# Convolution and decays of a state-space tail moved to TensorE, half of the expert mixture to GpSimd, keys negated

**Trace summary.** How to read it: one execution, slowest core, us unless ns; L and a number is a source line. 1 busy time by engine, 2 the same in 40 slices (tenths; PEclk the granted TensorE clock), 3 DMA queues, 4 the chain that set the end, 5 groups by cost and what they waited for, 6 DMA issues and landing times.

```text
span 219.0 us, 4330 instructions; the slowest of 8 cores (216.2 to 219.0 us)
## 1 busy us (share of the span) xinstructions
PE 196.1 (90%) x1500; PEld 128.3 (59%) x1500; DVE 148.8 (68%) x429; ACT 125.9 (58%) x290; POOL 47.3 (22%) x53
## 2 busy tenths in 40 slices
PE   5999999976969999999998997799998999999862
PEld 2656555545747686775654665576585544474551
DVE  2594956676687387887875655546576379989963
ACT  3246305339946558557559949845477684963380
POOL 2037150003343000124424302341000000035100
PEclk9999859995899999999999999999999999999975
DMA  6942499610000000212410200000000000000001
GB/s 132 301 187 96 148 331 299 203 36 0 3 0 6 1 0 3 96 40 102 119 75 10 49 3 3 0 3 1 1 3 0 0 0 0 0 0 3 3 0 48
DMA packets 5157, 12.63 MB, mean 58 GB/s; under 512 B 880, under 2 KB 1424, under 8 KB 4880
## 3 DMA queue, kind: packets, MB, share of 16 engines
q1 hardware_dynamic: 5136, 12.36, 18.0%
HBM read 6.82 MB, written 0.26 MB: 32 GB/s over the span
## 4 chain that ended last, share of the span: by engine, by line
PE 59%; DVE 25%; issue 6%; DMA 3%; ACT 3%; POOL 1%; SPq 1%; DVEq 1%; ACTq 0%
DVE MS L1295 5%; PE bank L582 5%; PE quad L636 4%; PE bank L414 4%; PE bank L673 4%; PE bank L479 3%; PE bank L555 3%; DMA MS<-tables 3%; PE bank L494 3%; PE quad L658 3%; DVE heads L1585 3%; PE bank L436 3%; PE bank L437 3%; PE bank L512 2%; DVE nmax L1392 2%
## 5 line engine op out<-in xcount | busy, mean ns | idle before, releaser
L1635 POOL TENSOR_TENSOR QK<-QK,swapped 128x512 f32<-128x512 f32 x16 | 20.4, 1288 | 53.4 <-DMA swapped<-sines 53.4
L1000 ACT ACTIVATE MS<-MS,fnm 128x128 f32<-128x128 f32 x64 | 24.9, 390 | 9.4 <-DVE fnm L1303 8.6
L1661 POOL TENSOR_TENSOR MS<-MS,frs 128x512 f32<-128x512 f32 x16 | 16.7, 1041 | 53.7 <-DVE frs L1306 53.7
L1295 DVE CUSTOM_DVE_ANT_0 MS<-bank,W,qn 128x128 f32<-128x128 f32 x64 | 18.6, 348 | 9.3 <-PE bank L494 7.9
L1392 DVE TENSOR_REDUCE nmax<-quad 128x4 f32<-128x1024 f32 x16 | 18.8, 1219 | 3.2 <-PE quad L636 3.0
L962 ACT ACTIVATE squares<-bank 128x512 f32<-128x512 f32 x16 | 9.6, 598 | 17.5 <-DVE sines L1262 17.3
L1073 ACT ACTIVATE PT<-quad 128x1024 f32<-128x1024 f32 x16 | 15.5, 1017 | 4.4 <-PE quad L658 3.8
L494 PE MATMUL bank<-QK 64*64 64x64 f32 (+2 forms) x256 | 14.6, 285 | 3.2 <-DVEq L1302 3.2
L414 PE MATMUL bank<-W 128*128 128x256 f32 x48 | 15.8, 427 | 1.3 <-ACTq L965 0.8
L494 PEld LDWEIGHTS bank<-QK 64*64 64x64 f32 (+1 forms) x256 | 10.6, 156 | 8.0 <-issue 5.5
L512 PE MATMUL bank<-W,MS 128*128 128x128 f32 x64 | 11.0, 297 | 4.4 <-DVEq L1302 1.8
(11 more groups left out here) (217 smaller groups left out, 426.9 us busy)
## 6 DMA issues: line engine op xcount, KB each, us to landing
swapped<-sines SPq DMA_DIRECT2D x32, 128.0 KB, 2.1
W<-w SPq DMA_DIRECT2D x1, 1562.0 KB, 15.6
W<-w SPq DMA_DIRECT2D x1, 1561.5 KB, 9.6
V<-V SPq DMA_DIRECT2D x8, 128.0 KB, 2.4
W<-w SPq DMA_DIRECT2D x1, 793.5 KB, 4.8
W<-w SPq DMA_DIRECT2D x1, 594.5 KB, 9.7
W<-w SPq DMA_DIRECT2D x1, 544.0 KB, 8.7
W<-w SPq DMA_DIRECT2D x2, 256.0 KB, 6.6
```

The lines of the kernel that those rows point to most:

```text
L1000: m = A(P, P, ACT.Exp, bias=pair_rows(fnm, b, s)[:, i:i + 1], accum_out=pair_rows(fsum, b, s)[:, i:i + 1])
L1295: dve.tensor_tensor_reduce(pair(MS, b, s)[:, c], t[:, a:a + 128], wt("band")[:, i % 2 * 128:i % 2 * 128 + 128], qn[:, 2 * b + i % 2, h:h + ...
L1635: gp.tensor_tensor(QK[:, p, :, tokens(b)], QK[:, p, :, tokens(b)], swapped[:, b, k % NSIN, :, :], ALU.add)\
L1661: gp.tensor_tensor(P, P, pair_rows(frs, b, s - 1).unsqueeze(2).to_broadcast([128, 4, 128]), ALU.mult)\
```

**Starting point.**

| what | value |
| --- | --- |
| median of three runs | 220.76 us |
| profiled execution | 220.79 us |
| its span, slowest core | 219.0 us |
| TensorE busy over the span | 196.1 us (90%) |
| VectorE, ScalarE, GpSimd busy | 148.8, 125.9, 47.3 us |
| last mixture step ends, VectorE | 210.5 us |
| VectorE, from 168 us on: 8 passes of the convolution | 6.1 us |
| 16 scans | 8.6 us |
| 16 mixture instructions | 8.6 us |
| like instruction on VectorE, 128x128 | 0.22 us |

**Task.**

```python
xn = layernorm(x)
s = latent_attention(xn)                 # 16 heads of 8
g = silu(local_transformer(xn))          # 2 layers: l2-normed q and k, rotary, windowed softmax, gelu MLP
x = x + s * g
xn = layernorm(x)
# s: mamba
z, xBC, dt = split(xn @ in_proj_w.T)     # 256, 512, 4
xBC = silu(causal_conv4(xBC, conv_w) + conv_b)
xs, B, C = split(xBC)                    # 256, 128, 128
dt = softplus(dt + dt_bias); dA = exp(-dt * exp(A_log))
S_t = dA_t * S_(t-1) + (xs_t * dt_t) B_t # 4 heads of 64
y = S_t C_t + D * xs
y = rmsnorm(y * silu(z)) * norm_w
s = xn + y @ out_proj_w.T
# g: mixture of 8 experts, 2 kept for each sequence
gates = softmax(top2(mean_t(xn) @ gate_w.T + gate_b))
g = silu(sum_e gates[e] * gelu(xn @ expert_w[e].T + expert_b[e]))
out = x + s * g
```

**Patch.** All four channel blocks are convolved on TensorE, four passes each with weights that GpSimd prepares, and ScalarE applies bias and silu from PSUM. The decays no longer come from scans: VectorE multiplies a triangle of ones by a head's log decays, TensorE sums them with another triangle into PSUM, and ScalarE exponentiates the 384 columns; the product with B and C is written in place. VectorE mixes the experts of the first sequence, GpSimd those of the second, with two instructions for each expert. In the local attention the key norms and the mask change sign, so that the scores are the negated ones: a minimum replaces the maximum and its negation, and the exponential has scale -1 and waits for one minimum at a time. The order of the tail's steps is new.

```diff
 C_STEPS = [
-    ("c_dt", 0), ("c_expert", 0), ("c_expert", 1), ("c_dt", 1), ("c_conv", 0), ("c_conv", 1), ("c_conv_bc",),
...
+    ("c_dt", 0), ("c_conv", 2), ("c_expert", 0), ("c_expert", 1), ("c_soft", 0), ("c_soft", 1), ("c_soft", 2),
+    ("c_soft", 3), ("c_soft", 4), ("c_expert", 2), ("c_expert", 3), ("c_dt", 1), ("c_gates",), ("c_conv", 3),
+    ("c_expert", 4), ("c_soft", 5), ("c_soft", 6), ("c_soft", 7), ("c_soft", 8), ("c_soft", 9), ("c_soft", 10),
+    ("c_mix", 0), ("c_soft", 11), ("c_soft", 12), ("c_expert", 5), ("c_conv", 0), ("c_soft", 13), ("c_tri", 0),
+    ("c_conv", 1), ("c_tri", 1), ("c_z",), ("c_mix", 1), ("c_mix", 2), ("c_tri", 2), ("c_tri", 3), ("c_decay", 0),
+    ("c_mix", 3), ("c_decay", 1), ("c_tri", 4), ("c_decay", 2), ("c_rows",), ("c_weight", 0), ("c_mix", 4),
+    ("c_mix", 5), ("c_tri", 5), ("c_decay", 3), ("c_decay", 4), ("c_tri", 6), ("c_tri", 7), ("c_state", 0),
+    ("c_state", 1), ("c_decay", 5), ("c_weight", 1), ("c_weight", 2), ("c_decay", 6), ("c_decay", 7), ("c_state", 2),
+    ("c_weight", 3), ("c_state", 3), ("c_weight", 4), ("c_expert", 6), ("c_weight", 5), ("c_state", 4),
+    ("c_state", 5), ("c_state", 6), ("c_y", 0), ("c_squares", 0), ("c_state", 7), ("c_y", 1), ("c_weight", 6),
+    ("c_weight", 7), ("c_mix", 6), ("c_mix", 7), ("c_expert", 7), ("c_out", 0), ("c_squares", 1), ("c_gate",),
+    ("c_end", 0), ("c_rstd",), ("c_end", 1), ("c_out", 1),
 ]
...
             def c_conv(j):
-                if j == 0:
...
+                pe.wait_ge(S["conv_weights"], XBC)
+                pe.wait_ge(*bank_free(("m_xbc", j)))
+                t, full = bank_to_fill(("m_xbc", j))
+                for k in range(TAPS):
+                    m = mm(rows2(t[:, :]), conv_w[:, j, k, :], cxp[:, :, k:k + SEQ], start=(k == 0),
+                           stop=(k == TAPS - 1))
+                m.then_inc(full, 1)
...
-            def c_decay(k):
...
+            def c_decay(n):
+                bb, h = n // MH, n % MH
+                pe.wait_ge(S["later"], n + 1)
+                pe.wait_ge(*bank_free(("m_dA", n)))
+                t, full = bank_to_fill(("m_dA", n))
+                mm(t[:, 0:256], later[:, n, 0, :], tri, start=True, stop=False)
+                mm(t[:, 128:256], dt_dA[:, 2 * bb + 1, h:h + 1].to_broadcast([128, 128]), tri[:, 0:128], start=False,
+                   stop=True)
+                mm(t[:, 256:384], later[:, n, 1, :], tri[:, 0:128], start=True, stop=True).then_inc(full, 1)
...
             def f_exps(l, b, s):
                 log_exp()
-                act.wait_ge(S["f_negmax", b], 5 * (l * FP + s + 1))
                 for i in range(4):
+                    act.wait_ge(S["f_negmax", b], 4 * (l * FP + s) + i + 1)
                     P = pair(MS, b, s)[:, i * 128:i * 128 + 128]
-                    m = A(P, P, ACT.Exp, bias=pair_rows(fnm, b, s)[:, i:i + 1],
+                    m = A(P, P, ACT.Exp, scale=-1.0, bias=pair_rows(fnm, b, s)[:, i:i + 1],
                           accum_out=pair_rows(fsum, b, s)[:, i:i + 1])
...
+            def c_conv(j):
+                table_of(ACT.Silu)
+                act.wait_ge(*bank_filled(("m_xbc", j)))
+                t, free = bank_to_read(("m_xbc", j))
+                A(cs[:, j, :], t[:, :], ACT.Silu, bias=col("cb", j)).then_inc(S["conv_silu"], 1)
+                k = conv_order.index(j)
+                act.wait_ge(S["conv_silu"], k + 1)
+                act.sem_inc(free, 1)
+            def c_decay(n):
+                bb, h = n // MH, n % MH
                 log_exp()
-                act.wait_ge(S["dt_a"], 1)
-                A(dt_dA, dt_dA, ACT.Exp).then_inc(S["dA"], 1)
+                act.wait_ge(*bank_filled(("m_dA", n)))
+                t, free = bank_to_read(("m_dA", n))
+                A(dec[bb][:, h, :], t[:, 0:384], ACT.Exp, scale=-1.0).then_inc(S["decay"], 1)
+                act.wait_ge(S["decay"], n + 1)
+                act.sem_inc(free, 1)
+            def c_z():
                 table_of(ACT.Silu)
-                for i, j in enumerate(range(XCONV, XBC)):
...
                         t, a = both[i // 2][0], s % 2 * SW + i % 2 * 128
                         dve.tensor_tensor_reduce(pair(MS, b, s)[:, c], t[:, a:a + 128],
                                                  wt("band")[:, i % 2 * 128:i % 2 * 128 + 128],
-                                                 qn[:, 2 * b + i % 2, h:h + 1], -3.0e38, ALU.add, ALU.max,
-                                                 pair_rows(fmx, b, s)[:, i:i + 1]).then_inc(S["f_negmax", b], 1)
-                    dve.wait_ge(S["f_negmax", b], 5 * k + 4)
+                                                 qn[:, 2 * b + i % 2, h:h + 1], 3.0e38, ALU.add, ALU.min,
+                                                 pair_rows(fnm, b, s)[:, i:i + 1]).then_inc(S["f_negmax", b], 1)
                     if s % 2 == 1:
+                        dve.wait_ge(S["f_negmax", b], 4 * k + 4)
                         for _, free in both:
                             dve.sem_inc(free, 1)
-                    TS(pair_rows(fnm, b, s), pair_rows(fmx, b, s), -1.0, None, ALU.mult).then_inc(S["f_negmax", b], 1)
...
+            def c_tri(n):
+                bb, h = n // MH, n % MH
+                dve.wait_ge(S["dt_a"], 1)
+                for i in range(2):
+                    m = TS(later[:, n, i, :], tri[:, 0:128], 1.0, dt_dA[:, 2 * bb + i, h:h + 1], ALU.add, ALU.mult)
+                m.then_inc(S["later"], 1)
...
-            def c_decay(k):
...
             def c_mix(e):
                 if e == 0:
-                    dve.wait_ge(S["gates"], NB)
+                    dve.wait_ge(S["gates"], 1)
                 dve.wait_ge(S["expert"], e + 1)
                 if e > 0:
                     dve.wait_ge(S["mixed"], e)
-                for bb in range(NB):
...
+                a = rows2(eg[e])[:, 0, :]
+                if e == 0:
+                    m = TS(mix[:, 0, :], a, gt[:, 0, e:e + 1], None, ALU.mult)
+                else:
+                    m = STT(out=mix[:, 0, :], in0=a, scalar=gt[:, 0, e:e + 1], in1=mix[:, 0, :], op0=ALU.mult,
+                            op1=ALU.add)
                 m.then_inc(S["mixed"], 1)
...
             def c_weights():
                 gp.wait_ge(weights("inp"), 16)
-                for i, j in enumerate(range(XCONV, XBC)):
+                for j in range(XBC):
                     rows = W[:, place["inp"][0] + DI + j * 128:place["inp"][0] + DI + j * 128 + 128]
-                    gp.tensor_tensor(conv_w[:, i, :, :], conv_w[:, i, :, :],
+                    gp.tensor_tensor(conv_w[:, j, :, :], conv_w[:, j, :, :],
                                      rows.unsqueeze(1).to_broadcast([128, TAPS, 128]), ALU.mult)\
                         .then_inc(S["conv_weights"], 1)
...
+            def c_mix(e):
+                gp.wait_ge(S["gates"], NB)
+                gp.wait_ge(S["expert"], e + 1)
+                a, share = rows2(eg[e])[:, 1, :], gt[:, 1, e:e + 1].to_broadcast([128, SEQ])
+                if e == 0:
+                    gp.tensor_tensor(mix[:, 1, :], a, share, ALU.mult).then_inc(S["mixed_pool"], 1)
+                    return
+                gp.tensor_tensor(a, a, share, ALU.mult).then_inc(S["shared"], 1)
+                gp.wait_ge(S["shared"], e)
+                gp.wait_ge(S["mixed_pool"], e)
+                gp.tensor_tensor(mix[:, 1, :], a, mix[:, 1, :], ALU.add).then_inc(S["mixed_pool"], 1)
...
+    put("tri", np.concatenate([-1.0 * (r[:, None] <= r[None, :]), np.full((128, 128), -1.0)], 1))
     put("center", np.eye(128) - 1.0 / D)
-    r = np.arange(128)
     for j in range(2):
-        put(f"pick{j}", (r[:, None] % QN_ROWS == 2 * j + r[None, :] // 64) * 1.0)
+        put(f"pick{j}", (r[:, None] % QN_ROWS == 2 * j + r[None, :] // 64) * -1.0)
         put(f"heads{j}", (2 * j + r[:, None] // 64 == np.arange(QN_ROWS)[None, :]) * 1.0)
     gap0 = r[:, None] - r[None, :]
     key1 = 128 + r[None, :] - np.where((r[:, None] < WIN) & (r[None, :] >= WIN), 2 * WIN, 0)
     gap = np.concatenate([gap0, 128 + r[:, None] - key1], 1)
-    put("band", np.where((gap < 0) | (gap > WIN), -1e30, 0.0))
+    put("band", np.where((gap < 0) | (gap > WIN), 1e30, 0.0))
```

More of the change, by code:

```diff
@@ L70, in layout @@
     parts = [
-        [("ident", 128), ("zeros", 128), ("qs", 2), ("ks", 2)],
+        [("ident", 128), ("qs", 2), ("ks", 2)],
         [(f"fqk0_{p}", 256) for p in range(2)],
@@ L80, in layout @@
         [("wl", 32), ("wq", PLANES * 128), ("wk", PLANES * 128), ("wv", 128), ("bq", PLANES), ("bl", 1)],
-        [("mean", 128), ("center", 128), ("wo", 128), ("bo", 1)],
+        [("mean", 128), ("center", 128), ("wo", 128), ("bo", 1), ("tri", SEQ)],
     ]
@@ L89, in layout @@
         parts.append([(n if n[:3] in ("fqk", "fv1") else f"{n}{l}", w) for n, w in rest])
-    parts.append([("inp", 2 * DI + 2 * NS + MH), ("cw", XCONV * TAPS), ("cwb", (XBC - XCONV) * TAPS * 128),
+    parts.append([("inp", 2 * DI + 2 * NS + MH), ("cwb", XBC * TAPS * 128),
```

(71 more changed lines are left out.)

**Effect.** New time over old: 1.0176, so slower.

The kernel after takes 224.37 us (median of 4 runs) where the kernel before took 220.61 us on the same chip: ratio 1.0176, with a 95% interval of 1.0151 to 1.0202, so it is slower by about 1.8%. One of the four runs of each kernel was in the slow state (242.48 and 245.53 us), and the ratio comes from the other three.

A forecast was written before the change was run, and what follows sets the result against it. VectorE's load looked like the tail's limit, with TensorE having hardly any room behind it. A tail of +4 us and 4 to 5 us back from attention nearly cancel: 219.5 us, range 212 to 226.

The forecast's parts named there:

- a tail that grows by 4 us: State-space layer and expert mixture after the second norm: net 7.6 - 2.5 - 1 = +4 us.
- an attention that gives 4 to 5 us back: Local attention: negated keys drop sixteen small VectorE instructions, exponentials start about 1 us sooner per unit; 4 to 5 us back.
- the 7.6 us by which the last expert's product was to end later: Tail: TensorE's work up to the last expert grows from about 30 to about 38.5 us; product ends near 213, not 205.6.
- The gain behind the last product: After the last expert's product: last mixture ends about 2.5 us later and not 5, VectorE being no longer behind.
- The better clock at the end: Transposes after the last mixture should run at a better clock, about 1 us.
- the first step of the mechanism: Attention: sixteen small VectorE instructions go, and each exponential starts after its own minimum, about 1 us sooner per unit.
- The rival that was named: Two more 1.28 us table loads and four banks stall TensorE, attention gives little: 227 us; slower by over 2% 0.21.

**Why the prediction was wrong.**

The forecast was 219.5 us, 1 us less than before; the kernel took 224.37 us, 3.8 more. Its sum had a tail that grows by 4 us and an attention that gives 4 to 5 us back. The first term was nearly right, by mechanism and in part by luck, and the second failed. Besides, these terms give 220.4 us (220.76 + 4.1 - 4.5), so the stated 219.5 lay 0.9 us below its own sum, and the 7.6 us by which the last expert's product was to end later are 7.4 by the ends it gave (near 213 less 205.6).

**The main cause of the slowdown: TensorE was already full in the tail, and the change gave it products of some 8.6 us more there; the end of its work in the tail up to the last expert moved by 7.4 us.** VectorE had looked like the limit, with most of the tail's chain on it; yet of the 30 us from 175 to 205 TensorE had been busy for 28.8. Four convolution passes for each block of x in place of one product, and decays as sums of 512 columns a head in place of broadcasts, moved the end of the last expert's product from 31.3 to 38.7 us behind the tail's first product. The prediction had put it at 38.5 us, as TensorE's work alone. That it came so near is partly luck: TensorE's busy time in this stretch rose from 30.0 to 37.1 us and not by 8.6, largely because the products of the experts, of z and of the state, which both kernels have, took 13.9 us after and 15.9 before; and 1.6 us are idle, 1.52 of them one wait for a triangle of VectorE. An f32 product of 512 columns takes 0.87 us at a granted clock of 1.00 (2.4 GHz), eight passes 7.03 us. The Trainium skill says in "FP8 and Floating Point Precision", section TensorE Precision Notes, that true FP32 takes four passes through the array. The trace agrees: 0.87 us at 2.4 GHz are 4.1 cycles for each of the 512 columns (an estimate).

The runs bear this out, with one thing added. With three of the four taps of x left out, which are six of the sixteen convolution products (5.2 us of TensorE), the kernel took 223.14 us, and the stretch from the tail's first product to the last silu fell from 41.5 to 39.5 us; TensorE then waited 2.2 us for banks that ScalarE, between table loads of 1.28 us, hadn't emptied. With three of those loads taken out instead and all taps in place, next to nothing was gained: 41.2 us and 224.28 us. With both it was 38.1 us and 221.43 us, 3.4 us less where the two alone make 2.2. TensorE is the first limit and ScalarE the second, some 2 us behind. With both relieved TensorE was busy for 4.7 us less up to the last expert's product and idle for 1.3 us more, which makes the 3.4; its longest waits are then those for VectorE's triangles, 2.1 us in all (1.5 in the kernel after). The 1.9 us that are then left over the 36.2 us of before go with the decays as far as the trace shows it: their products take 7.0 us where broadcasts took 3.6, and the triangles are theirs. No run has the decays by themselves, nor the new order of the steps, so how much of the slowdown each of these makes stays open.

**The gain behind the last product was forecast at 2.5 us and was 2.1.** The last expert needs 2.8 us from its product to the silu, 4.9 before, as VectorE is no longer late: its last mixture step ended 4.9 us behind that product and now ends 1.8 us behind it, GpSimd's 2.4 us, and the silu follows its table load at 2.8. **The better clock at the end was forecast at 1 us, and no gain from it is shown.** On the slowest cores the granted clock from the last silu to the end rose from 0.50 to 0.68 and this part fell by 0.35 us (8.43 to 8.08); but over all eight cores it took 8.0 to 8.5 us before and 8.1 to 8.9 after. Together the tail of the slowest cores grew by 4.9 us, and 4 had been forecast.

**The step that failed is the term of the attention: 4 to 5 us were forecast for the negated keys, and they give 1.0 us** (0.4 to 1.6): with the negated keys alone in the kernel before, the time was 219.68 against 220.57 us. The sign was right, and so was the first step of the mechanism: sixteen small instructions left VectorE, and the first exponential began 0.4 us after VectorE began its minimum and not 1.4 (read in the first burst, in which ScalarE takes four units of four exponentials one behind another). The mistake was to count a wait of an engine as time of the kernel. ScalarE's wait for the minima fell from 8.6 to 4.4 us; TensorE's wait for the scaled probabilities, behind which its next products stand, stayed: 5.9 us, where it was 6.0. The timelines of the first burst show why there. After the change ScalarE's first four exponentials and VectorE's next instruction on their sums are these (ScalarE's timeline, then VectorE's):

```profile
46.30 0.40 ACT L993 ACTIVATE MS<-MS,fnm 128x128 f32<-128x128 f32 x1 [2.66 <-DVE fnm L1294]
...
47.76 0.19 ACT L993 ACTIVATION_READ_ACCUMULATOR MS<-MS,fnm 128x1 f32 x1
```

```profile
49.70 0.08 DVE L1294 DVE_READ_ACCUMULATOR2_ANT fnm<- 128x1 f32 x1
50.02 0.18 DVE L1304 RECIPROCAL frs<-fsum 128x4 f32<-128x4 f32 x1 [0.24 <-DVE fnm L1294]
```

The sums are there at 47.95 us, but the reciprocal stands behind the minima of two further units in VectorE's own order and comes at 50.02. Before, the sums came at 49.46 and the reciprocal at 50.88 us. Of 1.5 us on ScalarE 0.86 reach the reciprocal, and 0.5 of these were there already, as this core began the burst at 45.90 and not at 46.40 us. In this burst the head start is won once and not for each unit: the exponentials of the four units begin 1.5, 1.5, 1.5 and 1.6 us earlier than before.

With 1.0 us in place of 4.5 in the same sum the forecast would have been near 224 us, on the side that was measured. The rival that was named, two more table loads that stall TensorE through the banks, did not take place as the first limit, since a kernel with three loads less took as long (224.28 us); it is the second one. Its other half, that attention gives little, came true. GpSimd's half of the mixture was no cause either: with the whole mixture back on VectorE the kernel took 226.55 us.

**What to carry to other kernels.**

Before work goes from the engine on the chain to another, look at how full that other one is in this very stretch: here it was busy for 9.6 of 10 us, and of products of 8.6 us given to it 7.4 came out up to the last of them, however much the first engine was relieved. A limit that is lifted is worth only the way to the next one: here two reliefs gave 2.0 and 0.2 us alone and 3.4 together. So two engines close behind one another have to be relieved together, and a trial of one alone says little. And time that an engine waits is a gain only if the engine that sets the end waits for the same thing.

**What the runs showed of the hardware that had not been expected.**

VectorE's instructions stretch while GpSimd works. Six instructions of 128x16 elements took 2.79 us with GpSimd's mixture beside them and 1.22 us without, four scalings of 128x128 took 2.07 and 0.88. In the kernel after itself four such scalings take 0.86 us from 193.27 us on, when GpSimd's mixture pauses. The Trainium skill, "SBUF — State Buffer", section Who interferes with whom, states that GpSimd and VectorE share a pair of SBUF ports, that a VectorE instruction with two SBUF inputs contends with a GpSimd instruction that reads SBUF, and that one in a mode with two ports contends with GpSimd. The six instructions have two SBUF inputs, and their rows agree; whether the scalings run in such a mode no run here shows. It cost TensorE nothing before 200 us.

A change of table cost ScalarE up to 1.45 us: at most 0.17 us of idling and a load of 1.28, after which the next instruction starts at once where its data are there (178.04, 178.21 and 179.50 us in the kernel after). The Trainium skill, "ScalarE: Activation LUTs", section What ACT_TABLE_LOAD costs, puts a load at 1.283 us and the whole switch at 2.66 us with a drain; the load agrees, and for the whole the trace's smaller number holds here.

TensorE's clock parted the cores of one run. With the whole mixture on VectorE cores 1 and 6 both waited 2.31 us at the same place. On core 6 the granted clock of the stretch behind it was 0.51, the lower level of 1.2 GHz; core 1, with the same wait some 2.6 us earlier, kept 1.00. Cores 2 and 4 went the way of core 6. Stretches of core 6, then of core 1:

```profile
204.00:206.50 2.50, 1.36 (x8) 1.29 (x9) 2.33 (x9) 0.18 (x1) 0.01 (x1) 1.00 0.03 7
206.50:210.00 3.50, 3.50 (x15) 2.83 (x16) 0.00 (x0) 1.30 (x4) 2.03 (x3) 0.51 0.01 2
```

```profile
200.00:204.00 4.00, 1.69 (x13) 1.37 (x10) 3.62 (x10) 0.29 (x1) 1.40 (x2) 1.00 0.02 4
204.00:206.50 2.50, 2.50 (x20) 1.98 (x19) 0.11 (x1) 1.55 (x4) 1.96 (x2) 1.00 0.01 3
```

It cost core 6 about 1.6 us (43.9 and 42.3 us from the tail's first product to the last silu). In the kernel before, too, the cores part along with the clock: they begin the tail at 171.8 to 172.3 us where the mean clock from 20 to 60 us was 0.91, and at 174.1 to 174.5 where it was 0.83; the slowest core sets the time.
